# Graph network block on 8 cores: key mask of the last two graphs applied after the exponentials, a new start order, and a first product split in two

## The edit

- For graphs 2 and 3 (POST) `scores_t` leaves out its four identity matmuls. The mask M1 of these graphs holds 1 and 0 instead of 0 and -1e30, and a new DVE step for each head, `key_cut`, computes min(PT, 3e38) * M1 in place; `tile_sum` and `weighted` wait for it. There are 16 such steps on a core.
- At the start nine `keep_warm` matmuls stand in a row, where there were 4, 2 and 4 around the vector broadcast and the first transposes. The nine later ones are gone, and 2 and 1 stand between the early steps. Altogether there are 12 instead of 19.
- The products of graph 0 leave out the GAT's columns, and wait for the weights alone. `first_columns` adds these columns with 4 matmuls of 2 columns afterwards; the outputs of these products wait for it.
- The lists of all engines have a new order and the banks are dealt anew. `residual` goes partly from POOL to DVE, `tile_sum` of graphs 2 and 3 partly from DVE to POOL, and some gate steps change place.

```diff
+    POST = (2, 3)
...
-        p_add = sems("p_add", 2 * GRAPHS)
+        p_add, p_mask = sems("p_add", 2 * GRAPHS), sems("p_mask", GRAPHS)
...
+
                 if t == 0:
                     if g == 0:
+                        pe.wait_ge(w0_in, 16)
+                    if g == 1:
                         pe.wait_ge(wa_made, 1)
                     pe.wait_ge(h_out[g], 1)
                 ps = take(k, ("wh", t, g), wh_out, T * g + t + 1)
+                n = F + 2 if g else F
                 for f in range(FT):
-                    last = pe.matmul(ps[:, 0:F + 2], HT[g % 2][:, f, t * P:(t + 1) * P], w0s[:, f, :], start=(f == 0), stop=(f == FT - 1))
-                last.then_inc(wh_mm, 1)
+                    last = pe.matmul(ps[:, 0:n], HT[g % 2][:, f, t * P:(t + 1) * P], w0s[:, f, 0:n], start=(f == 0), stop=(f == FT - 1))
+                if g:
+                    last.then_inc(wh_mm, 1)
+
+            def first_columns():
+
+                pe.wait_ge(wa_made, 1)
+                for t in range(T):
+                    for f in range(FT):
+                        last = pe.matmul(ring["wh", t, 0][:, F:F + 2], HT[0][:, f, t * P:(t + 1) * P], w0s[:, f, F:F + 2], start=(f == 0), stop=(f == FT - 1))
+                    last.then_inc(wh_mm, 1)
 
             def sibling_rows(g, k):
...
+                    if g not in POST:
+                        pe.wait_ge(m1_made[g], 1)
                     if g == 0:
                         pe.wait_ge(sel_made, 2 * FT)
                     pe.wait_ge(m_out, g + 1)
                 ps = [take(ks[r], ("st", HG * o + r, g), p_exp, NH * g + HG * o + r + 1) for r in range(HG)]
-                for r in range(HG):
-                    pe.matmul(ps[r][:, :], identb[:, :], flat(M1[g][:, :, :]), start=True, stop=False)
+                if g not in POST:
+                    for r in range(HG):
+                        pe.matmul(ps[r][:, :], identb[:, :], flat(M1[g][:, :, :]), start=True, stop=False)
                 for r in range(HG):
                     d = slice(r * DK, (r + 1) * DK)
                     pe.matmul(ps[r][:, :], sel[d, o, :], NMT[g % 2][d, :].rearrange("p (a n) -> p a n", a=1).broadcast_to([DK, T, N]),
-                              start=False, stop=False)
+                              start=g in POST, stop=False)
                 for t in range(T):
                     for r in range(HG):
...
                     pe.wait_ge(v_out, g + 1)
-                pe.wait_ge(p_exp, NH * g + HG * (o + 1))
+                if g in POST:
+                    pe.wait_ge(p_mask[g], HG * (o + 1))
+                else:
+                    pe.wait_ge(p_exp, NH * g + HG * (o + 1))
                 ps = take(k, ("pv", o, g), c_out, FT * g + o + 1)
                 for t in range(T):
...
 
             pe.wait_ge(c_made, 7)
-            keep_warm(4, 0); vector_rows(0); keep_warm(2, 1); feature_transposes(0, 1); keep_warm(4, 2)
-            products(0, 0, 2); products(1, 0, 3); feature_transposes(1, 4); sibling_rows(0, 5); products(0, 1, 6)
-            feature_transposes(2, 7); products(1, 1, 1); products(0, 2, 0); products(1, 2, 2); sibling_rows(1, 3)
-            graph_sum(0, 4); feature_transposes(3, 5); keep_warm(9, 6); sibling_rows(2, 6); bias_rows(7)
-            graph_sum(1, 1); feature_transposes2(0, 3); products(0, 3, 4); products(1, 3, 0); qk_product(0, 0, 2)
-            qk_product(1, 0, 6); sibling_rows(3, 5); feature_transposes2(1, 1); values(0, 3)
-            scores(0, 0, 4, 0, 2, 5); graph_sum(2, 7); scores(1, 0, 6, 3, 1, 4); qk_product(0, 1, 0)
-            qk_product(1, 1, 7); values(1, 2); scores(0, 1, 5, 6, 0, 3); max_transposes(0, 1); graph_sum(3, 7)
-            scores_t(0, 0, 4, 2, 1, 5); feature_transposes2(2, 6); scores_t(1, 0, 7, 0, 3, 4); qk_product(0, 2, 2)
-            scores(1, 1, 6, 1, 5, 7); feature_transposes2(3, 0); qk_product(1, 2, 3); weighted(0, 0, 4, added=4)
-            scores(0, 2, 2, 6, 1, 3); weighted(1, 0, 5, added=4); max_transposes(1, 7); gate_x(0, 4)
-            scores_t(0, 1, 2, 6, 7, 1); c_transposes(0, 3); gate_c(0); scores_t(1, 1, 5, 0, 2, 6)
-            weighted(0, 1, 7, added=4); scores(1, 2, 3, 1, 4, 5); qk_product(1, 3, 0); qk_product(0, 3, 2)
-            values(2, 6); max_transposes(2, 3); scores(0, 3, 1, 0, 4, 5); weighted(1, 1, 2, added=4)
-            scores(1, 3, 7, 6, 3, 1); values(3, 0); gate_x(1, 4); scores_t(0, 2, 5, 7, 0, 6); c_transposes(1, 2)
-            max_transposes(3, 3); gate_c(1); scores_t(1, 2, 1, 5, 7, 3); weighted(0, 2, 2, added=4); gate_x(2, 0)
-            scores_t(0, 3, 6, 4, 1, 5); weighted(1, 2, 7, added=4); scores_t(1, 3, 2, 3, 6, 4); gate_c(2)
-            weighted(0, 3, 1, added=4); c_transposes(2, 7); weighted(1, 3, 5, added=4); gate_x(3, 2, 3)
-            c_transposes(3, 6); gate_c(3, 0); gate_c(3, 1)
+            keep_warm(9, 0); feature_transposes(0, 0); vector_rows(1); products(0, 0, 2); products(1, 0, 3)
+            first_columns(); feature_transposes(1, 4); keep_warm(2, 5); sibling_rows(0, 5); products(0, 1, 6)
+            products(1, 1, 7); keep_warm(1, 0); feature_transposes(2, 0); sibling_rows(1, 1)
+            feature_transposes(3, 2); products(0, 2, 3); graph_sum(0, 4); products(1, 2, 5); products(0, 3, 6)
+            graph_sum(1, 7); products(1, 3, 0); bias_rows(1); feature_transposes2(0, 2); sibling_rows(2, 4)
+            qk_product(0, 0, 7); sibling_rows(3, 3); qk_product(1, 0, 5); feature_transposes2(1, 1); values(0, 2)
+            scores(0, 0, 4, 6, 0, 7); qk_product(0, 1, 5); scores(1, 0, 1, 3, 2, 4); qk_product(1, 1, 6)
+            values(1, 5); scores(0, 1, 0, 7, 1, 6); graph_sum(2, 3); max_transposes(0, 5); graph_sum(3, 2)
+            scores_t(0, 0, 4, 0, 3, 5); feature_transposes2(2, 7); scores_t(1, 0, 2, 4, 1, 0)
+            scores(1, 1, 6, 3, 5, 7); qk_product(0, 2, 2); qk_product(1, 2, 4); weighted(0, 0, 6, added=4)
+            scores(0, 2, 1, 0, 2, 3); weighted(1, 0, 4, added=4); feature_transposes2(3, 5); max_transposes(1, 7)
+            values(2, 1); scores_t(0, 1, 6, 0, 4, 7); scores(1, 2, 2, 1, 3, 5); c_transposes(0, 6)
+            qk_product(0, 3, 0); scores_t(1, 1, 2, 4, 7, 1); qk_product(1, 3, 3); weighted(0, 1, 5, added=4)
+            scores(0, 3, 0, 2, 6, 4); max_transposes(2, 3); gate_x(0, 7); scores_t(0, 2, 1, 3, 0, 5)
+            weighted(1, 1, 2, added=4); scores(1, 3, 6, 1, 4, 3); gate_c(0); values(3, 0)
+            scores_t(1, 2, 5, 6, 7, 1); weighted(0, 2, 4, added=4); max_transposes(3, 3); gate_x(1, 0)
+            scores_t(0, 3, 5, 6, 7, 3); gate_x(2, 2); weighted(1, 2, 1, added=4); c_transposes(1, 5)
+            scores_t(1, 3, 6, 7, 4, 3); gate_c(1); weighted(0, 3, 6, added=4); gate_c(2); c_transposes(2, 5)
+            weighted(1, 3, 1, added=4); gate_x(3, 7, 4); c_transposes(3, 3); gate_c(3, 0); gate_c(3, 1)
 
         @block.vector
...
                 dve.wait_ge(adjt_in[g], 16)
-                dve.tensor_scalar(M1[g][:, :, :], ADJT[g][:, :, :], 0.0, NEG, ALU.is_equal, ALU.mult).then_inc(m1_made[g], 1)
+                if g in POST:
+                    dve.tensor_scalar(M1[g][:, :, :], ADJT[g][:, :, :], 0.0, None, ALU.not_equal).then_inc(m1_made[g], 1)
+                else:
...
 
+            def key_cut(u, g):
+
+                dve.wait_ge(m1_made[g], 1)
+                dve.wait_ge(p_exp, NH * g + u + 1)
+                dve.scalar_tensor_tensor(out=PT[u][:, :, :], in0=PT[u][:, :, :], scalar=BIG, in1=M1[g][:, :, :], op0=ALU.min,
+                                         op1=ALU.mult).then_inc(p_mask[g], 1)
+
             def tile_sum(u, g):
-                dve.wait_ge(p_exp, NH * g + u + 1)
+                if g in POST:
+                    dve.wait_ge(p_mask[g], u + 1)
+                else:
+                    dve.wait_ge(p_exp, NH * g + u + 1)
                 dve.tensor_tensor(PA[u][:, :], PT[u][:, 0, :], PT[u][:, 1, :], ALU.add).then_inc(p_add[FT * g + u // HG], 1)
 
...
@@ -530,26 +562,28 @@
                     dve.wait_ge(out_done[g % 2], 16)
                 dve.tensor_tensor(OUT[g % 2][:, tiles(t), :], D[g % 2][:, tiles(t), :], XC[g % 2][:, tiles(t), :], ALU.add).then_inc(fin[g], step(t))
 
-            selections(); statistics(0, 0); normalise(0, 0); gat_vectors(); statistics(0, 1); normalise(0, 1)
-            statistics(0, 2); gat_mask(1); normalise(0, 2); key_mask(1); gat_maxima(0); statistics(0, 3)
-            normalise(0, 3); gat_inverse(0); gat_weights_norm(0); gat_mask(2); weights(0); gat_maxima(1); weights(1)
-            gat_inverse(1); statistics(1, 0); gat_mask(3); query_mask(0); normalise(1, 0); features_out(3)
-            weights(2); query_mask(1); relu_low(0); statistics(1, 1); gat_maxima(2); normalise(1, 1); weights(3)
-            gate_bias(); gat_inverse(2); gat_maxima(3); relu_low(1); score_max(0, 0); score_max(1, 0)
-            score_max(2, 0); score_max(3, 0); score_max(4, 0); score_max(5, 0); gat_inverse(3); score_max(6, 0)
```

(96 more changed lines are left out.)

## The computation

```python
h = jnp.maximum(_layernorm(x, axis=-1), 0.0)
# layer 0
Wh = h @ W
e = leaky((Wh @ a1)[:, :, None] + (Wh @ a2)[:, None, :])     # two extra columns: h @ (W a1), h @ (W a2)
attention = softmax(where(adj > 0, e, -9e15), axis=1)
x = x + leaky(attention @ Wh)
h = jnp.maximum(_layernorm(x, axis=-1), 0.0)
# layer 1, 8 heads of 32
scores = einsum('bqhd,bkhd->bhqk', q, k) / sqrt(32)
attn = softmax(where(adj != 0, scores, -inf), axis=-1)
c = einsum('bhqk,bkhd->bqhd', attn, v)
gate = sigmoid(concat([c, h]) @ Wg.T + bg)
x = x + gate * h + (1 - gate) * c
```

## Baseline

| | |
|---|---|
| time, median of 3 runs | 114.13 us (113.96 to 114.8) |
| profiled execution | 114.13 us, span of the slowest core 112.2 us |
| spans of the 8 cores | 110.9 to 112.2 us |
| mean granted TensorE clock of a core | 0.989 to 0.995 |
| PE busy | 103.3 us, 92% of the span |
| PE weight loads (overlap PE) | 73.2 us, 65% |
| DVE busy | 75.1 us, 67% |
| ACT busy | 63.7 us, 57% |
| POOL busy | 39.0 us, 35% |

### Its profile

One profiled execution on the slowest core, in us unless ns is written; L12 is line 12 of the kernel. 1 busy time (PEld: TensorE's weight loads), 2 busy tenths in 40 slices (PEclk: granted clock), 3 DMA queues, 4 the chain that ended last, 5 costly groups with the idle time before them and its releaser, 6 DMA issues.

```text
span 112.1 us, 2494 instructions; the slowest of 8 cores (110.9 to 112.2 us)
## 1 busy us (share of the span) xinstructions
PE 103.3 (92%) x892; PEld 73.2 (65%) x892; DVE 75.1 (67%) x281; ACT 63.7 (57%) x147; POOL 39.0 (35%) x46
## 2 busy tenths in 40 slices
PE   2999999989999999999999999999999999999900
PEld 1257688468996897568657856976966575656800
DVE  2659379697999997767968331969926471446561
ACT  4112699977795273489433559452228865679070
POOL 7009542597961400428000366600007001152600
PEclk9999999999999999999999999999999999999997
DMA  3699989200000000000000000200000020000023
GB/s 78 194 286 292 230 210 314 84 0 3 6 0 0 6 0 0 0 0 0 9 0 0 0 6 0 94 6 0 0 0 6 0 94 0 6 3 0 0 94 97
DMA packets 6158, 5.93 MB, mean 53 GB/s; under 512 B 513, under 2 KB 6145, under 8 KB 6146
## 3 DMA queue, kind: packets, MB, share of 16 engines
q1 hardware_dynamic: 6146, 5.77, 17.7%
HBM read 4.72 MB, written 1.05 MB: 51 GB/s over the span
## 4 chain that ended last, share of the span: by engine, by line
PE 85%; ACT 9%; issue 2%; DVE 1%; POOL 1%; POOLq 0%; DVEq 0%
PE bank L238 8%; PE bank L144 7%; PE bank L278 7%; PE bank L145 7%; PE bank L146 7%; PE bank L258 6%; PE bank L322 6%; PE bank L266 6%; PE bank L178 5%; PE bank L194 5%; PE bank L154 4%; PE bank L261 3%; PE bank L288 3%; PE bank L332 2%; ACT E L602 2%; PE bank L169 2%
## 5 line engine op out<-in xcount | busy, mean ns | idle before, releaser
L737 POOL TENSOR_TENSOR PA<-PT 128x256 f32<-128x256 f32 x17 | 13.0, 780 | 37.4 <-ACT PT L642 37.3
L478 DVE CUSTOM_DVE_ANT_0 SM<-bank,MN 128x256 f32<-128x256 f32 x64 | 22.7, 418 | 1.8 <-PE bank L238 1.8
L642 ACT ACTIVATE PT<-bank 128x512 f32<-128x512 f32 x32 | 17.0, 598 | 11.6 <-PE bank L266 11.6
L733 POOL TENSOR_TENSOR X<-X,HR 128x512 f32<-128x512 f32 x4 | 5.9, 1484 | 14.0 <-ACT HR L616 14.0
L496 DVE TENSOR_TENSOR PA<-PT 128x256 f32<-128x256 f32 x15 | 6.7, 460 | 4.8 <-ACT PT L642 4.5
L178 PE MATMUL bank<-w0s,HT 128*128 128x258 f32 x32 | 9.2, 437 | 0.1
L238 PE MATMUL bank<-KT,QT 32*128 32x256 f32 x128 | 9.2, 400 | 0.0
L724 POOL TENSOR_SCALAR M<-ADJT 128x512 bf16<-128x512 int32 x3 | 6.0, 2003 | 8.6 <-DMA ADJT<-in_adjt 8.5
L154 PE MATMUL bank<-identb 128*128 128x512 bf16 x19 | 6.9, 510 | 2.1 <-POOL identb L693 2.1
L278 PE MATMUL bank<-PT,V 128*32 128x256 f32 x128 | 8.6, 385 | 0.0
L258 PE MATMUL bank<-M,identb 128*128 128x512 bf16 x32 | 8.2, 380 | 0.2 <-ACT PT L642 0.2
(11 more groups left out here) (119 smaller groups left out, 247.3 us busy)
## 6 DMA issues: line engine op xcount, KB each, us to landing
X<-in_x SPq DMA_DIRECT2D x4, 256.0 KB, 5.9
ADJT<-in_adjt SPq DMA_DIRECT2D x4, 256.0 KB, 8.0
ADJ<-in_adj SPq DMA_DIRECT2D x4, 256.0 KB, 8.4
out_dram<-OUT SPq DMA_DIRECT2D x3, 256.0 KB, 2.6
w0s<-in_w SPq DMA_DIRECT2D x1, 256.0 KB, 5.1
raw<-in_wq SPq DMA_DIRECT2D x1, 256.0 KB, 8.4
raw<-in_wk SPq DMA_DIRECT2D x1, 256.0 KB, 9.1
raw<-in_wv SPq DMA_DIRECT2D x1, 256.0 KB, 10.7
```

The costliest lines, as they stand in the source:

```text
L478: last = dve.tensor_tensor_reduce(out=SM[u][:, t, :], in0=ring["s", u, g][:, t * N:(t + 1) * N], in1=MN[g][:, t, :], scale=-1.0, scalar=BI ...
L642: act.activation(flat(PT[u][:, :, :]), ring["st", u, g][:, :], ACT.Exp, scale=SCALE).then_inc(p_exp, 1)
L737: pool.tensor_tensor(PA[u][:, :], PT[u][:, 0, :], PT[u][:, 1, :], ALU.add).then_inc(p_add[FT * g + u // HG], 1)
```

## Measured

The kernel now needs 1.0% less time.

The changed kernel takes 0.990 of the time before (95% interval 0.987 to 0.992): 112.4 to 113.8 us against 114.06 us. That ratio compares 7 of 20 executions; in the other 13 one to three of the eight cores had a span of 114.6 to 114.9 us, 24 of 160 core spans in all, and the median of all 20 is 116.5 us. In 27 executions of the kernel before, the highest of 216 core spans was 112.6 us.

What follows compares the result with a forecast made beforehand. It took PE to bound the kernel where the change acts and summed 114.1 - 3.5 - 0.8 - 0.3 + 0.4 + 0.8 = 110.7 us, 8 times in 10 between 108.6 and 113.2 us.

Steps and rivals of the forecast that it cites:

- The masks and the cuts: PE's list and DVE's new work: mask matmuls removed, 3.5 us less, waits on cuts 0.8 us more, 2.7 us net.
- Sixteen mask matmuls off PE's list: Four groups of four mask matmuls leave PE, each group taken as 0.87 us, so 3.5 us less.
- late cuts: PE's weighted sums wait for DVE's cuts, mostly hidden by some 5 us of other PE work; 0.8 us more.
- DVE had room: DVE can take the cuts: in 80 to 100 us it is busy for 9.7 of 20 us.
- The length of a cut: 16 cuts of 128x512 on DVE, 0.69 us by the nearest row, 11 us over the last 45 us.
- The start: PE before the first scores: 0.8 and 0.3 us less, 0.4 us more for column matmuls, 0.7 us less on every core.
- the nine idle matmuls at 20 us: PE at 20.4 us: 2.1 us of idle matmuls go, but they filled a wait; 0.8 us less credited.
- the earlier first product: PE's first product no longer waits for the vectors; later waits take most back, 0.3 us less credited.
- the column matmuls: Four matmuls added to PE's list at the start, with their weight loads, about 0.4 us more.

## Review

### Why the prediction was wrong

The prediction said 110.7 us, 3% less than the 114.1 us before, from a gain where the masks go and a gain at the start. Measured were 1.0% less in the executions without a late core (one whose clock rises late, as told below; in the changed kernel such a core has a span of 114.6 us or more), and 116.5 us, 2.1% more, as the median of all. The main cause is the start: it was to become 0.7 us shorter on every core, and on the slowest core it became 2.1 us longer in the profiled execution, and by estimate some 5 us longer on the late cores.

**The masks and the cuts: the mechanism right, the size 0.3 to 0.5 us too large.** Sixteen mask matmuls off PE's list were put at 3.5 us less and late cuts at 0.8 us more, 2.7 us net. The stage from the first scores to the last gate matmuls went from 71.9 to 69.7 us on each core. With the masks put back on PE and all else left new it took 72.0 to 72.2 us, so they are worth 2.4 us net, and PE's wait for the last cut is 0.9 us. That DVE had room was right with the new order: the mask change alone, with the cuts put into the old order ahead of where each is needed, made the stage 2.8 us longer, and the kernel 2.3% slower.

**The length of a cut: too short, at no cost.** It was taken as 0.69 us, from a step of the same size that reads PSUM. On core 0 a cut took 0.68 us where GpSimd was idle and about 1.22 us where it added halves of PT at the same time, 0.88 us on average, and 14 instead of 11 us in all. Two cuts, the first beside such a sum:

```profile
91.06 1.22 DVE L520 SCALAR_TENSOR_TENSOR PT<-PT,M 128x512 f32<-128x512 f32 x1
...
100.28 0.68 DVE L520 SCALAR_TENSOR_TENSOR PT<-PT,M 128x512 f32<-128x512 f32 x1
```

The Trainium skill, GPSIMD Engine Reference, section "1. Specifications", says that GpSimd shares its SBUF interfaces with VectorE and contends with its instructions of two SBUF inputs; the trace agrees, by these numbers. DVE was busy for nearly all of the time from 80 to 100 us, yet PE waited 0.9 us in all for cuts.

**The start: the step that failed, and the main cause of the outcome.** It was credited with 0.7 us less on every core: 0.8 for the nine idle matmuls at 20 us, 0.3 for the earlier first product, less 0.4 for the column matmuls. In the profiled execution the first scores of core 1 began 1.6 us earlier than on the slowest core before (31.2 against 32.8 us), but those of core 0 2.1 us later, at 34.9 us. The time is that of the slowest core: 2.2 us gained in the middle, 2.1 us lost at the start, and the span went from 112.2 to 112.0 us. In the other six executions without a late core the slowest span was 110.6 to 111.5 us; less 69.7 us for the middle and 7.4 us for the rest, its first scores began by estimate at 33.5 to 34.4 us, 0.7 to 1.6 us later than before. Two things make core 0 late, and together they are nearly the 3.7 us between it and core 1. Its column vectors wait for the load of x of graph 1, which landed 2 us later than on core 1. And PE idled for 1.2 us then, after which its clock was at 1.2 GHz for over 3 us; eight products took 3.63 instead of 1.98 us. On another core this happened at 26 us, behind two waits of 0.7 and 1.2 us that nothing filled. The prediction read the nine idle matmuls as a filler of a wait and gave the clock no term; in the kernel before, with them, no core fell to the lower level here. Its term for the four column matmuls was too small as well: they hold PE's list for 0.8 us instead of 0.4 us, from 10.40 to 11.21 us on a core of the kernel with six idle matmuls ahead of them.

With idle matmuls in the two later waits and ahead of the first products, and the column vectors made first, no traced core showed the granted clock at the lower level before the end, none but the one late core began its first scores after 33.1 us, and the one execution without a late core took 111.47 us, 0.977 of the kernel before, where the change as it is has 0.990; that is 0.8 us above the forecast. That run changed several things at once, and this time is a single one. Moving the column vectors alone gave no more than the change itself (0.989), and filling the first gap alone with six idle matmuls gave 112.87 us in its one execution without a late core. Whether the nine later idle matmuls of the old kernel kept its clock up, or its order, which had no such waits, no run separates.

**What the prediction did not see at all: the rise of the clock at the start.** Before, PE worked at 1.2 GHz until 9 to 12 us on every core; the matmuls' durations say so (an idle matmul each 0.43 us at 7.6 us, each 0.22 us at full speed), though the granted clock reads as full there. Nine idle matmuls in a row brought the rise forward to 5 to 8 us on most cores. On some it did not. No execution of the changed kernel with such a core was traced, but four variants of it were, and the one with all masks on PE has the same start: on its two late cores the array was still at 1.2 GHz at 15 us, the lower level came again from 31 to 35 us behind the two later waits, and the first scores came at 37.7 to 37.9 us. With 69.7 us for the middle and 7.4 us for the rest that makes an estimated span of 114.8 to 115.0 us; 24 of the 160 core spans of the changed kernel are 114.6 to 114.9 us. These cores are why the median of all executions is 116.5 us. With the old arrangement of the first idle matmuls alone restored, none of 80 core spans was above 112.7 us, and the gain over the kernel before was gone as well (0.999); that run was on another chip than the other experiments, and the new arrangement was not run beside it. The Trainium skill, TensorE: Matmul & The Clock Gate, section "What's actually happening", says that the slow clock is the default, that activity lifts it, and that the number of slow matmuls at the start varies from run to run of the same kernel; the trace agrees that the slow stretch varies, here from core to core: the first products took 1.99 or 3.78 us on cores of one execution. Why the new arrangement misses the rise on some cores, rather than on all or none, no run here shows.

### What to carry to other kernels

Idle matmuls can have two uses, to lift the clock at the start and to fill waits after which it falls, and a change that drops or moves them must be costed for both; at the start that is read from the durations of matmuls and not from the granted clock. A kernel on many cores takes the time of the unluckiest one: look at the spans of all cores, over many executions, before a gain of 3 us on the median core is counted. Work moved from the bottleneck engine to another needs an order that leaves the bottleneck something to do meanwhile: here the same change gave 2.4 us in one order and cost 2.8 us in another.

### What the runs showed of the hardware

Matmuls ran at half speed from the start until after 15 us on some cores, while PE was busy almost without a gap from 2.1 us on (two idle matmuls took 1.06 us at 15 us, 0.59 us at full speed), and the record of the granted clock says full speed there. Idle gaps of PE of 0.7 and 1.2 us, less than 2 us apart, were followed by 3 to 4 us at the 1.2 GHz level on some cores and by none on others with the same gaps; a gap of 0.6 us, with one of 0.2 us behind it, was followed by that level too. A cut of two SBUF inputs took 1.22 us beside a GpSimd sum and 0.68 us alone.
